# Two graph layers over a dense adjacency matrix: places 4 to 6 take part of their row sums from natural rows, and three units of place 7 are loaded again

### What is the reference?

```python
h = relu(layernorm(x))
d = adj.sum(axis=1) ** -0.5
x = x + ((adj * d[:, None] * d[None, :]) @ h) @ L0_W.T
h = relu(layernorm(x))
node = h @ W1                                   # 4096 x 16
mix = einsum('nk,nkf->nf', node, einsum('nc,kcf->nkf', h, W2))
x = x + relu(adj @ mix + node @ b)
```

### What does the change do?

Places 4 to 6 get far slots. The panel of place 4 ends at place 6, that of place 5 at place 6, that of place 6 at place 6. The far parts, one chunk wide, are loaded in natural rows, and the units (7, 4), (7, 5), (7, 6) are loaded at place 7 behind its last rows. The load of the third part of x is put ahead of place 4; its statistics stand between the column sums and the degrees of place 4, its scales behind the column sum of place 5, and the low parts of the small weights ahead of the degrees of place 7.

```diff
--- before.py
+++ after.py
@@ -42,7 +42,7 @@
 
              (7, 1): 0, (7, 2): 2, (7, 3): 6}
 
-FAR_SLOT = {1: 4, 2: 1, 3: 1}
+FAR_SLOT = {1: 4, 2: 1, 3: 1, 4: 8, 5: 10, 6: 11}
 
 X_LOTS = [(28, 32), (0, 16), (16, 28)]
 
@@ -53,10 +53,10 @@
 
 
 def kept(q):
-    return 2 if q in FAR_SLOT else E
-
-
-AGAIN = {4: (4, 1), 5: (5, 2), 6: (6, 3)}
+    return max(min(2, 6 - q), 0)
+
+
+AGAIN = {4: [(4, 1)], 5: [(5, 2)], 6: [(6, 3)], 7: [(7, 4), (7, 5), (7, 6)]}
 
 
 HALVED = (1, 2, 3, 4)
@@ -127,7 +127,7 @@
         stats = sb("stats", [P, T, 6])
         tmp = sb("tmp", [P, 5, T])
         ln = sb("ln", [P, T, 2])
-        natsum = sb("natsum", [P, 4, G])
+        natsum = sb("natsum", [P, NM, G])
         rows = sb("rows", [P, T])
         root = sb("root", [P, T])
         dnew = sb("dnew", [P, G])
@@ -498,8 +498,9 @@
                     load_strip(k)
 
             def load_again(p):
-                slot, (p, q) = slots[:, UNIT_SLOT[AGAIN[p]], :], AGAIN[p]
-                sp.dma_start(slot, unit_source(group_at(p), group_at(q))).then_inc(s_again[p], 16)
+                for unit_at in AGAIN[p]:
+                    sp.dma_start(slots[:, UNIT_SLOT[unit_at], :],
+                                 unit_source(group_at(p), group_at(unit_at[1]))).then_inc(s_again[p], 16)
 
             def load_unit(u, c):
                 sp.dma_start(unit[u], unit_source(u, c)).then_inc(s_unit[u], 16)
@@ -541,14 +542,16 @@
             load_panel(3, 1)
             load_far(3, HG, G)
             load_strips(3 * G + HG, 4 * G)
+            load_x(2)
 
             sp.wait_ge(s_natsum, 4 * G)
             sp.wait_ge(s_step, 3 * G)
             load_panel(4, 0)
+            load_far(4, 0, HG)
             load_again(4)
             load_strips(4 * G, 4 * G + HG)
             load_panel(4, 1)
-            load_x(2)
+            load_far(4, HG, G)
             load_strips(4 * G + HG, 5 * G)
             for q in range(5, NC):
                 if q < NM:
@@ -556,12 +559,16 @@
                 else:
                     sp.wait_ge(s_half, halves_of(q - 2)[1])
                 load_panel(q)
-                if q in AGAIN:
+
+                sp.wait_ge(s_natsum, q * G)
+                if q in FAR_SLOT:
+                    load_far(q)
+                if q < NM:
                     load_again(q)
-                if q < NM:
                     load_strips(q * G, (q + 1) * G)
                 else:
                     load_last_rows()
+                    load_again(q)
                 load_last_units(q - 1)
             sp.wait_ge(s_half, halves_of(NM - 1)[1])
             load_last_units(NM)
@@ -675,6 +682,9 @@
 
             def half_high_part(n):
                 used = half_used(n)
+                p, c, j = HALVES[n]
+                if (p, c + 1) in AGAIN[p]:
+                    act.wait_ge(s_again[p], 16 * len(AGAIN[p]))
                 if used > halves_of(NM)[0]:
                     act.wait_ge(s_done, HALVES[used - 1][1] + 1)
                 elif used > 0:
@@ -710,8 +720,6 @@
                 if q not in CUT:
                     continue
                 features_high(q)
-                if q == 6:
-                    act.wait_ge(s_again[q], 16)
                 first, end = halves_of(q)
                 if q == NM - 2:
 
@@ -907,11 +915,15 @@
                 return nc.vector.scalar_tensor_tensor(out=dst[:, 0:n, 1], in0=tmp[:, 1, 0:n], scalar=-0.5, in1=rstd,
                                                       op0=ALU.mult, op1=ALU.mult)
 
-            def stats_x(lot):
+            def some_stats(lot, first, end):
                 a, b_ = X_LOTS[lot]
                 dve.wait_ge(s_x[lot], 16)
-                for t in range(a, b_):
+                for t in range(a + first, min(a + end, b_)):
                     v.inc(nc.vector.bn_stats(stats[:, t, :], tile(xs, t)))
+
+            def stats_x(lot, first=0):
+                a, b_ = X_LOTS[lot]
+                some_stats(lot, first, b_ - a)
                 v.wait(dve)
                 variance(stats[:, a:b_, :], b_ - a, v).then_inc(s_var, 1)
 
@@ -1046,16 +1058,18 @@
             for q in HALVED:
                 for h in sums_of(q):
                     column_sum(q, h)
+
+                    if (q, h) == (4, 0):
+                        some_stats(2, 0, 6)
+                    if (q, h) == (4, 1):
+                        stats_x(2, 6)
                     degrees(q, h)
                     if (q, h) == (1, 0):
                         add_rest(0)
                     for t in tiles_of(h):
                         add_strip(q * G + t)
-                if q == 4:
-                    weights_low()
-                    stats_x(2)
-                    scales_x(2)
             column_sum(NM - 2, None)
+            scales_x(2)
             degrees(NM - 2, None)
             for q in range(NM - 2, NM):
                 first, end = halves_of(q)
@@ -1066,6 +1080,7 @@
                 half_low_parts(first, first + 5)
                 column_sum(q + 1, None)
                 if q + 1 == NM:
+                    weights_low()
                     degrees(NM, None)
                 half_low_parts(first + 5, end)
                 if q + 1 < NM:
@@ -1271,7 +1286,7 @@
                 later = p - 1 if p in HALVED and t < HG else None
                 chunks = [c for c in range(NM) if c not in CUT.get(p, ()) and c != later]
                 for i, c in enumerate(chunks):
-                    if t == 0 and (p, c + 1) in AGAIN.values():
+                    if t == 0 and (p, c + 1) in AGAIN.get(p, ()):
                         pe.wait_ge(s_again[p], 16)
                     ins = product(k, c, k == 0)
                     if p in HALVED and t == HG - 1 and i == 2:
```

### What does the profiler show before the change?

One profiled execution on the slowest core, in us unless ns is written; L12 is line 12 of the kernel. 1 busy time (PEld: TensorE's weight loads), 2 busy tenths in 40 slices (PEclk: granted clock), 3 DMA queues, 4 the chain that ended last, 5 costly groups with the idle time before them and its releaser, 6 DMA issues.

```text
span 578.0 us, 6582 instructions
## 1 busy us (share of the span) xinstructions
PE 527.9 (91%) x1992; PEld 355.2 (61%) x1992; DVE 448.4 (78%) x827; ACT 311.4 (54%) x522; POOL 100.6 (17%) x116
## 2 busy tenths in 40 slices
PE   0855998999959999999999999898999999999997
PEld 0322443444434666767777778675788788887785
DVE  2567787888879567957678989887888888888885
ACT  3355223230004429455577768785666767677673
POOL 0000000000000000015466666888000000000000
PEclk9976999999989999999999999999999999999999
DMA  8999999999967976500000000008899999999931
GB/s 337 430 414 428 422 415 418 391 402 391 423 258 255 358 296 255 219 2 2 0 2 1 2 0 2 0 23 303 322 372 376 359 366 392 384 359 399 381 149 30
DMA packets 27533, 149.36 MB, mean 258 GB/s; under 512 B 2880, under 2 KB 7152, under 8 KB 14448
## 3 DMA queue, kind: packets, MB, share of 16 engines
q1 hardware_dynamic: 22752, 145.76, 63.8%
q10 hardware_dynamic: 4752, 3.24, 1.8%
HBM read 146.90 MB, written 2.10 MB: 258 GB/s over the span
## 4 chain that ended last, share of the span: by engine, by line
PE 61%; DMA 11%; DVE 11%; POOL 7%; issue 4%; ACT 3%; SPq 1%; POOLq 0%; DVEq 0%; ACTq 0%
PE ps L1353 18%; PE ps L1258 14%; PE ps L1359 10%; DMA slots<-adj 5%; DMA strips<-adj_t 5%; PE ps L1336 4%; PE ps L1238 4%; POOL accs L597 4%; PE ps L1240 4%; PE ps L1239 3%; POOL accs L599 2%; DVE slot_r L1043 2%; DVE accs L1137 1%; DMA slots<-adj_h 1%; POOL mixed_lo L608 1%
## 5 line engine op out<-in xcount | busy, mean ns | idle before, releaser
L1147 DVE TENSOR_TENSOR adj_lo<-units,adj_hi 128x2048 fp32r<-128x2048 f32 x64 | 149.3, 2337 | 31.5 <-ACT adj_hi L785 31.4
L785 ACT ACTIVATE adj_hi<-units 128x2048 fp32r<-128x2048 f32 x64 | 122.7, 1922 | 53.9 <-PE ps L1359 53.9
L1258 PE MATMUL ps<-strips,feat 128*128 128x512 f32 x248 | 119.4, 629 | 25.5 <-ACT feat L646 23.3
L1353 PE MATMUL ps<-adj_hi,mixed_hi 128*128 128x512 f32 x256 | 100.8, 394 | 2.4 <-ACT adj_hi L785 2.4
L1258 PEld LDWEIGHTS ps<-strips,feat 128*128 128x128 f32 x248 | 49.3, 203 | 85.9 <-issue 76.6
L1353 PE MATMUL ps<-adj_hi,mixed_lo 128*128 128x512 f32 x256 | 99.9, 390 | 0.0
L597 POOL TENSOR_TENSOR accs<-accs,prods 128x512 f32<-128x512 f32 x32 | 45.3, 1417 | 296.8 <-DVE accs L1137 296.8
L774 ACT ACTIVATE prods<-ps,node 128x128 f32<-128x128 f32 x256 | 69.8, 388 | 15.8 <-PE ps L1240 14.9
L1359 PE MATMUL ps<-adj_lo,mixed_hi 128*128 128x512 f32 x256 | 71.0, 399 | 1.4 <-DVE adj_lo L1147 1.3
L939 DVE TENSOR_TENSOR part<-part,strips 128x3072 f32<-128x3072 f32 (+6 forms) x26 | 56.4, 2168 | 1.6 <-DMA strips<-adj_t 0.3
L1353 PEld LDWEIGHTS ps<-adj_hi,mixed_hi 128*128 128x128 f32 x256 | 48.1, 188 | 13.4 <-ACT adj_hi L785 3.3
(11 more groups left out here) (124 smaller groups left out, 622.8 us busy)
## 6 DMA issues: line engine op xcount, KB each, us to landing
units<-adj_u SPq DMA_DIRECT2D x64, 1024.0 KB, 6.8
slots<-adj_h SPq DMA_DIRECT2D x26, 512.0 KB, 14.7
slots<-adj_u SPq DMA_DIRECT2D x12, 1024.0 KB, 10.7
slots<-adj SPq DMA_DIRECT2D x4, 2048.0 KB, 17.2
strips<-adj_t SPq DMA_DIRECT2D x5, 1536.0 KB, 14.8
strips<-adj_t SPq DMA_DIRECT2D x3, 1792.0 KB, 20.9
strips<-adj_t SPq DMA_DIRECT2D x4, 1280.0 KB, 17.3
slots<-adj SPq DMA_DIRECT2D x4, 1024.0 KB, 21.2
```

Source lines behind the costliest of these rows:

```text
L785: nc.scalar.activation(adj_hi[u % 2][:, :], unit[u], ACT.Copy).then_inc(s_hi, 1)
L1147: nc.vector.tensor_tensor(adj_lo[u % 2][:, :], unit[u], adj_hi[u % 2][:, :].bitcast(F32), ALU.subtract).then_inc(s_lo, 1)
L1258: return nc.tensor.matmul(dst, feat[:, k, :], chunk_of(k, c), start=start, stop=False)
L1353: nc.tensor.matmul(out_bank[h][:, :], m, adj_hi[u % 2][:, j * CH:(j + 1) * CH], start=False, stop=False)
```

### How fast was the old version?

| what | before |
|---|---|
| median of 3 runs | 581.24 us |
| the profiled execution | 579.81 us |
| its span | 578.0 us |
| PE busy | 527.9 us (91%) |
| VectorE busy | 448.4 us (78%) |
| ScalarE busy | 311.4 us (54%) |
| GpSimd busy | 100.6 us (17%) |
| HBM read | 146.90 MB |

### What was predicted before the run?

The prediction took TensorE to set the pace where the change acts. Its terms, 6.1 + 2.0 - 0.7 - 0.3 = 7.1 us gained and carried to the end, gave 574.1 us, range 572.0 to 577.5 us.

### Did it help?

The edit saved 1.5% of the run time.

The changed kernel takes 572.9 us (median of four runs, 571.97 to 573.67) against 581.67 us of the kernel before, timed beside it: ratio 0.9848, 95% interval 0.9816 to 0.9880, so 7.0 to 10.7 us faster. The forecast was 574.1 us. Of the ten executions of one kernel further down (three additions put back), two took 777 and 2254 us; its ratio leaves them out.

What follows compares the result with a forecast made beforehand.

Steps and rivals of the forecast that it cites:

- The removal of the wait: At the column sum of place 5, 8.4 us leave VectorE's path, so TensorE's whole wait of 6.1 us goes.
- The margin: The column sum of place 5 would be ready about 2 us before TensorE asks for it.
- The clock: From the row sums of place 5 on, the pause slows TensorE's clock, costing up to 2.4 us; 2 us counted as won.
- 0.7 us of waiting for the features of place 5: At place 5, a 2.4 us chain of roots, coefficients and ReLU behind four remaining products costs about 0.7 us.
- 0.3 us for the statistics ahead of the degrees of place 4: At place 4, statistics put ahead of the degrees cost some 0.3 us.
- 4 us to spare at place 7: At place 7, seven units load in 18 us at about 400 GB/s, leaving some 4 us after the 7 us shift.
- the strongest rival: Seven units land so late that place 7 waits 9 us; kernel about 583 us; no chance of its own given.

### Why was the prediction right, and where its sum was off?

**The main cause.** The kernel became 8.8 us faster (581.67 to 572.9 us) because one late sum is no longer late. TensorE had waited 6.1 us for the column sum of place 5, the sum over loaded blocks of adj that VectorE must finish before TensorE can take the row sums of that group of 512 rows. VectorE split weights, took the statistics of the third part of x and added a third unit (1 MB block) first. The change makes the sum ready about 1.2 us before it is wanted. The runs show this in both directions: with VectorE's work moved and no new far parts the kernel took 575.31 us (ratio to before 0.9887, 0.9845 to 0.9929; wait 1.5 us), with the far parts and no moved work 578.27 us (0.9962, wait 3.6 us), and with six additions of VectorE put ahead of this one sum in the changed kernel 582.34 us (1.0016, wait 6.0 us); in the trace of the last TensorE was 8.15 us behind the changed kernel at 246 us, and 0.8 us behind the one before.

**The removal of the wait, forecast as the whole 6.1 us: right.** What was to leave the path (5.9 us of work and two additions of 1.24 us) was larger than the wait, and the trace after shows no wait at all. The margin was forecast as 2 us and was 1.2 us: half of the statistics now sit ahead of the degrees of place 4's second half, and the strips of that half are added 3.4 us behind its row sums instead of 2.2 us, so 1.2 of the 5.9 us had only moved ahead.

**The clock, forecast as 2 us: right in kind, too small.** The row sums fell from 1.87 to 0.79 us and the forty matmuls behind them from 19.02 to 17.27 us, together 2.8 us. Of these 2.6 us are clock; the other 0.3 us is that the row sums take 1.05 us behind a wait and 0.79 us without one, both at full clock. The 2 us were guessed below the 2.4 us that a window of 20 us at 0.88 gave; the window of 6.5 us at 0.59 that begins where the pause ends gives 2.7 us and was the row to read. The granted clock has two levels here, full (2.4 GHz) and half (1.2 GHz): 0.50 stood in a whole window of 4 us with the far parts alone, and 1.00 in the same place after the change. The Trainium skill, "TensorE: Matmul & The Clock Gate", section "What's actually happening", says that the gate passes either all pulses or half of them and that the engine's own activity releases it; the trace agrees with the two levels.

**0.7 us of waiting for the features of place 5: wrong, it did not come.** The forecast set a chain of 2.4 us (roots, coefficients, ReLU) against four remaining products, and 0.7 us is what is left if these are four matmuls of 0.43 us. The trace has two matmuls for each product of this stage, so eight remained, 3.4 us. The chain took 2.5 us (164.9 to 167.4 us), and the first matmul with the new features started at 168.2 us, 0.9 us later. The forty matmuls that hold this place take 17.27 us, 0.43 us each, the pace of the 26 in 11.27 us elsewhere.

**0.3 us for the statistics ahead of the degrees of place 4.** TensorE shows no wait for them, so this cost was not seen. The changed kernel does come to place 4's second row sums 0.6 us later (150.75 against 150.12 us), but 0.36 us of it stood already at 113 us, before the change can act on the column sums, and four profiled kernels that are the same up to there had these row sums at 149.7, 150.0, 150.2 and 150.6 us. The 0.6 us is within what executions differ by.

**4 us to spare at place 7: wrong.** The seven units of place 7, three of them new there, were to land in 18 us at 400 GB/s; they took 25.2 us from the first issue at 191.3 to 216.5 us. In that time 9.0 MB moved at 357 GB/s, not 7.3 MB at 400. The rate was 295 GB/s up to 197 us, while the seven were issued, 422 GB/s up to 210 us and 281 GB/s behind that. The sum left out that two units of the last chunk, issued from 183 us, landed only at about 193 us, and that W2, 1 MB more, is loaded from ScalarE's queue at 205.8 us: its landing took 9.2 us instead of 4.6 us, so it shared the engines with them. The Trainium skill, "DMA: Bandwidth & Descriptors", section "Queues, rings and completion order", says that each DMA engine takes turns between the queues that have work; the doubled landing time agrees. So the strongest rival, place 7 waiting for its units, did come in kind, but with 1.5 us on ScalarE and 0.8 us of the time, not 9 us. With a semaphore for each of the three units ScalarE's wait was gone and the stretch behind the row sums of place 7 was 0.9 us shorter, as before the change; its median, 573.01 us, shows no gain, and the interval (0.9822 to 0.9903) is wider than 0.9 us.

**The sum.** 6.1 + 2.8 - 0.6 - 0.8 = 7.5 us, which is the difference of the two spans (578.0 and 570.5 us), though the 0.6 us is of the size by which executions differ anyway, and two differences of 0.1 to 0.2 us cancel. The forecast 6.1 + 2.0 - 0.7 - 0.3 = 7.1 us came near it partly by luck: a clock term too small and a feature wait that never was stood against a give-back that was left out and a later start that nothing ties to the change. The medians differ by 8.8 us with an interval from 7.0 to 10.7 us, which holds both.

### What carries over to other kernels?

Look for the one wait of the pacing engine and at what its releaser did in the microseconds before; work that nothing needs yet, there statistics and weight splits, is cheap to move and here gave 1.13 of 1.52% (each within 0.4%). Look up how many matmuls of the trace one product of the kernel is, here two in full float32, before what is left of them is set against a chain. Price a pause of TensorE as the pause and what follows it: read the granted clock in a window that begins where the pause ends, not in a long one. When a load moves later, count everything queued ahead of it and on other queues, and let each consumer wait for its own unit.

### What did the runs show of the hardware that was not expected?

How the cost of a pause depends on its length, at one place of the kernel, the row sums of place 5, in one profile of each kernel:

| wait of TensorE | forty matmuls behind it | granted clock behind it |
|---|---|---|
| none (the change) | 17.27 us | 1.00 |
| 1.5 us (VectorE's work moved, no new far parts) | 17.27 us | 1.00 |
| 2.1 us (the change, three additions put ahead of the sum) | 18.97 us | 0.57 from 168 to 172 us |
| 3.6 us (far parts, no work moved) | 19.53 us | 0.50 from 168 to 172 us |
| 6.0 us (the change, six additions put ahead) | 19.18 us | 0.53 from 168 to 172 us |
| 6.1 us (before) | 19.02 us | 0.59 from 169.5 to 176 us |

The forty matmuls lose 1.7 to 2.3 us, and the row sums 0.8 us more in the three kernels that waited 3.6 us or longer. So the clock's share is 1.7 to 3.1 us, and it was no larger behind 6 us than behind 3.6 us. It was there at 2.1 us and absent at 1.5 us. But length alone does not decide it. The stretch from the eight matmuls of the last chunk (at 236 to 247 us) to the end has the same work in all kernels, with a pause of 1.4 us near 365 us and one of 1.6 to 2.5 us near 400 us. It took 332.3 us before the change, 332.2 us after it and with the far parts alone, but 333.8 us with the moves alone and 334.0 us with a semaphore for each unit (slow clock behind the first pause), 334.7 us with three additions (behind the second) and 335.0 us with six (behind both). At 85 us, where the changed kernel and the one with a semaphore for each unit still do the same, both wait 1.4 to 1.5 us, and the clock from 85 to 89 us was 1.00 in the first and 0.57 in the second: the edit can't be the reason. Four executions of the changed kernel had mean clocks from 0.974 to 0.985. The Trainium skill, "TensorE: Matmul & The Clock Gate", section "What's actually happening", says that the number of slow matmuls at a kernel's start varies from run to run of one kernel; the case at 85 us shows the like in the middle of one. For the falls near 365 and 400 us one profile of each kernel can't tell such chance from an effect of the edit. A difference of under 3 us between two spans of this kernel should be read stretch by stretch, with the clock's windows beside it.
